# Finer waits at the start of each attention head: sums of squares per slice, and the copy of V in two halves

## The edit

The sum of squares of K's slice s (which writes the bank that V's slice s was read from) waits for the bias addition of V's slice s; before, the first of the four waited for the last of the additions. The copy of V is made as two copies of 1024 columns: the first waits for the first eight transposes, the second for all. Of the first group's scores, the first waits for the first half (it overwrites that half of psA), the second for the second half.

```diff
@@ emit_w_mms: the bias additions
                     inc="DV")
+                dv_qkv_evac_s[(h, wi, s)] = dv_bank_free
@@ emit_mh_mms: the sums of squares
             if which == 1:
                 wait.append(("DV", dv_red_d[(0, s)]))
-            if s == 0 and (which == 1 or h == 0):
+                wait.append(("DV", dv_qkv_evac_s.get(
+                    (h, 2, s), dv_qkv_evac_d[(h, 2)])))
+            elif s == 0 and h == 0:
                 wait.append(("DV", dv_qkv_evac_d[(h, 2)]))
@@ the loop over heads
+        nh = NT // 2
+        pe_vtr_half = 0
         for t in range(NT):
             w = wait if t == 0 else ()
             tgt = p.op("tensor", lambda e, t=t: e.transpose(
                 psA_bf[:, t * 128:(t + 1) * 128], vstage[:, t * 128:(t + 1) * 128],
-                eye_sb[:]), wait=w, inc="PE" if t == NT - 1 else None)
+                eye_sb[:]), wait=w,
+                inc="PE" if t in (nh - 1, NT - 1) else None)
+            if t == nh - 1:
+                pe_vtr_half = tgt
...
-        dv_vch[h] = p.op("vector", lambda e: e.tensor_copy(
-            v_sb[:], psA_bf[:, 0:NT * 128]), wait=[("PE", pe_vtr)], inc="DV")
+        dv_vch_lo[h] = p.op("vector", lambda e, nh=nh: e.tensor_copy(
+            v_sb[:, 0:nh * 128], psA_bf[:, 0:nh * 128]),
+            wait=[("PE", pe_vtr_half)], inc="DV")
+        dv_vch[h] = p.op("vector", lambda e, nh=nh: e.tensor_copy(
+            v_sb[:, nh * 128:NT * 128], psA_bf[:, nh * 128:NT * 128]),
+            wait=[("PE", pe_vtr)], inc="DV")
@@ emit_score
             wait = [("SC", psbuf_last_rd[hb])]
+            split_ok = NT * 128 == 2048
             if j == 0:
-                wait += [("DV", dv_vch[h]), ("DV", dv_qkv_all)]
+                wait.append(("DV", dv_qkv_all))
+                wait.append(("DV", dv_vch_lo[h] if (g == 0 and split_ok)
+                             else dv_vch[h]))
                 if g == 0:
                     wait.append(("DV", dv_mx_d[1]))
+            elif g == 0 and j == 1 and split_ok:
+                wait.append(("DV", dv_vch[h]))
```

More of the change, by code:

```diff
@@ L292, in build_program @@
     dv_vch = {}
+    dv_vch_lo = {}
     gidx = 0
@@ L308, in build_program @@
     dv_qkv_evac_d = {}
+    dv_qkv_evac_s = {}
     pe_w_done_d = {}
```

## The program it belongs to

```python
q = jnp.einsum('bpd,hde->bphe', x, W_Q) + b_Q     # x: layer norm of (8, 2048, 2048)
k = jnp.einsum('bpd,hde->bphe', x, W_K) + b_K
v = jnp.einsum('bpd,hde->bphe', x, W_V) + b_V
scores = jnp.einsum('bqhe,bkhe->bhqk', q, k) / ATTN_SCALE
scores = jnp.where(causal, scores, IGNORE)
attn = jax.nn.softmax(scores, axis=-1)
z = jnp.einsum('bkhe,bhqk->bqhe', v, attn)
out = jnp.einsum('bqhe,hed->bqd', z, W_O) + b_O
```

## Where the time went without the edit

| what | value |
|---|---|
| time, median of 2 runs | 2375.13 us (2374.76 to 2375.5) |
| the profiled execution's own time | 2374.52 us |
| its span on the slowest core | 2372.9 us (8 cores: 2365.8 to 2372.9) |
| TensorE busy (PE) | 1877.4 us, 79% |
| VectorE busy (DVE) | 938.2 us, 40% |
| ScalarE busy (ACT) | 614.0 us, 26% |
| GpSimd busy (POOL) | 240.4 us, 10% |
| copies of V (L573) | 16, median 1225 ns |
| scores (L585) that waited for the copy of V | 27.0 us in 16 waits |
| sums of squares (L486) that waited for V's bias additions | 44.7 us in 15 waits |

### Profiler output for the unedited kernel

How to read it: one execution, slowest core, us unless ns; L and a number is a source line. 1 busy time by engine, 2 the same in 40 slices (tenths; PEclk the granted TensorE clock), 3 DMA queues, 4 the chain that set the end, 5 groups by cost and what they waited for, 6 DMA issues and landing times.

```text
span 2372.9 us, 27278 instructions; the slowest of 8 cores (2365.8 to 2372.9 us)
## 1 busy us (share of the span) xinstructions
PE 1877.4 (79%) x8336; PEld 805.4 (34%) x8336; DVE 938.2 (40%) x1696; ACT 614.0 (26%) x785; POOL 240.4 (10%) x558
## 2 busy tenths in 40 slices
PE   1566887878788796887878878787855899999995
PEld 1232323323233332333323233232323344444442
DVE  3443333333333233332323333333346555555553
ACT  1134041231403214032240412314157211111111
POOL 1001010110101101010110211111011000000000
PEclk9768998989889898998989989898886899999997
DMA  6231212212112130221202142342035133333320
GB/s 157 86 83 21 29 17 22 25 15 30 17 20 28 14 32 12 24 27 14 29 10 29 16 58 26 49 60 39 16 110 197 47 89 89 89 89 89 89 76 40
DMA packets 178474, 119.33 MB, mean 50 GB/s; under 512 B 168100, under 2 KB 168100, under 8 KB 170148
## 3 DMA queue, kind: packets, MB, share of 16 engines
q0 software_dynamic: 107200, 75.51, 18.0%
q1 hardware_dynamic: 71140, 42.07, 7.1%
HBM read 125.97 MB, written 25.17 MB: 64 GB/s over the span
## 4 chain that ended last, share of the span: by engine, by line
PE 65%; ACT 9%; DVE 8%; issue 8%; POOL 4%; DMA 3%; DVEq 2%; ACTq 0%; POOLq 0%; SPq 0%
PE psA L364 10%; PE psB L364 9%; PE psE L672 8%; ACT ptil L599 6%; PE psC L364 5%; PE psA L762 5%; PE psC L871 5%; PE psB L762 5%; PE psC L635 3%; POOL ptil L625 3%; PE psE L871 2%; PE psD L871 2%; PE psD L364 2%; PE psE L364 2%; DMA c<-x 2%
## 5 line engine op out<-in xcount | busy, mean ns | idle before, releaser
L654 DVE TENSOR_TENSOR ptil<-ptil,c 128x512 bf16<-128x512 bf16 x640 | 220.4, 420 | 480.1 <-ACT c L644 474.0
L364 PE MATMUL psA<-arena_a,wbuf 128*128 128x512 bf16 x1024 | 305.0, 385 | 5.0 <-ACT arena_a L276 3.1
L364 PE MATMUL psB<-arena_a,wbuf 128*128 128x512 bf16 x1024 | 303.7, 383 | 2.8 <-ACT arena_a L276 2.8
L672 PE MATMUL psE<-ptil,v 128*128 128x512 bf16 x640 | 188.2, 390 | 52.0 <-DVE ptil L654 52.0
L599 ACT ACTIVATE ptil<-psA,mbias 128x1024 bf16<-128x1024 f32 x160 | 178.3, 1114 | 183.2 <-PE psE L672 78.2
L635 PE MATMUL psC<-ptil,onem_sb 128*128 128x512 bf16 x640 | 182.6, 399 | 52.2 <-POOL ptil L622 25.5
L503 ACT ACTIVATE srow<-srow 1x1 f32<-1x1 f32 x32 | 6.5, 202 | 821.4 <-DVE srow L498 821.4
L625 POOL TENSOR_TENSOR ptil<-ptil,tri_sb 128x128 bf16<-128x128 bf16 x256 | 109.0, 426 | 890.3 <-ACT ptil L599 890.2
L599 ACT ACTIVATE ptil<-psB,mbias 128x1024 bf16<-128x1024 f32 x160 | 177.1, 1107 | 0.0
L585 PE MATMUL psA<-qt,kt 128*128 128x512 bf16 x320 | 109.5, 427 | 78.6 <-ACT ptil L599 51.5
L871 PE MATMUL psC<-arena_a,c 128*128 128x512 bf16 x512 | 153.4, 381 | 16.5 <-DVE c L855 16.5
(11 more groups left out here) (130 smaller groups left out, 2144.4 us busy)
## 6 DMA issues: line engine op xcount, KB each, us to landing
c<-fw POOLq DMA_DIRECT2D x16, 1024.0 KB, 5.9
ptil<-x SPq DMA_DIRECT2D x16, 1024.0 KB, 6.7
out<-wbuf POOLq DMA_DIRECT2D x16, 1024.0 KB, 9.2
wbuf<-wq POOLq DMA_DIRECT2D x16, 512.0 KB, 6.7
wbuf<-wk POOLq DMA_DIRECT2D x16, 512.0 KB, 6.6
c<-x SPq DMA_DIRECT2D x8, 1024.0 KB, 5.1
wbuf<-wv POOLq DMA_DIRECT2D x16, 512.0 KB, 6.5
zs<-c SPq DMA_DIRECT2D x64, 128.0 KB, 1.9
```

The source lines that it names most:

```text
L364: e.matmul(banks[bidx], wslot[sl][:, c * 128:(c + 1) * 128], ln1t3[:, c, s * SLW:(s + 1) * SLW], start=(c == 0), stop=(c == NCH - 1)),
L654: dv_norm[j] = p.op("vector", lambda e, j=j, g=g: e.tensor_tensor(pslot[j], pslot[j], rbc[g % 2], ALU.mult), wait=wait, inc="DV")
L672: pe_av = p.op("tensor", lambda e, j=j, chunks=chunks: e.matmul(psE[:, 0:GQ], v_sb[:, j * 128:(j + 1) * 128], pslot[j], start=(j == 0), st ...
```

## A guess before measuring

The prediction took a serial chain from V's last projection matmul to the first exponential as the bound. Savings of 11 and 16 us made 27 us, about 2348 us, lowered to 2346 us for the clock; range 2331 to 2356 us.

## On the chip

New time over old: 0.9882, so faster.

The changed kernel takes 2347.95 us (median of 7 runs) against 2375.22 us before (6 runs): 0.9882 of the time, 95% interval 0.9869 to 0.9896. That is 28 us less by the ratio, and it lies within 2%.

The account below looks back on a forecast made before the run.

Parts of the forecast that it names:

- The sums of squares wait for their own slice: Before VectorE's first maximum: idle 0.63 and 0.84 us goes, about 0.07 us hand-over stays; 0.75 us in 15 heads, 11 us.
- The copy in halves: Transposes to first exponential: second half ends 0.54 us earlier, first score under it saves 0.43 us; 16 us over 16 heads.
- The clock: TensorE between V's projection and first exponential: shorter pause may keep 2.4 GHz longer, worth up to another 16 us.
- The strongest way to slower: Four scattered matmuls in the pause delay clock recovery; next query group's matmuls slow, 65 us lost, about 2413 us; slower chance 0.02.
- the 0.35 us hand-over: Between the end of V's one copy and the scores: 0.35 us, read from the rows, with no saving forecast on it.

## Afterwards

### Why the prediction was right, and where its terms were off

The main cause is the one that was forecast: in every head a serial chain stands between the last projection of V and the first exponential, nothing else fills it, and two waits in it were longer than the data needed. Making them finer took 12.1 us and 19.7 us out of the chain (8-core means over 15 and 16 heads), and about 4 us came back in the rest of the heads: 28.2 us less span, from 2368.9 to 2340.6 us. The forecast was 27 us from the waits and 2346 us in all; 2347.95 us was measured. Each half of the change was run alone: the finer waits of the sums of squares took 12.1 us out of their stretch and left the copy's within 0.6 us (2369.0 us against 2376.4); the copy in halves took 18.9 us out of its own and left the other within 0.3 us (2360.4 us).

- **The sums of squares wait for their own slice.** Forecast: VectorE loses its idle time before the first maximum, 0.75 us in each of 15 heads, 11 us. The idle time went completely; the maximum begins 2.64 us after V's first bias addition in every head on every core, where it was 3.35 or 3.56 us. That is 0.71 or 0.92 us a head, 0.81 on average, 12.1 us in all. The step was right, its size a little low. It was also not what its own rows give: idle times of 0.63 and 0.84 us less 0.07 us of hand-over make 0.67 us, 10 us in all. No hand-over was left; the maximum's record begins 0.08 us before the record of the last addition ends, so the gain was the idle time and 0.08 us more.

- **The copy in halves.** Forecast: 0.54 us because the second half ends earlier than the whole, and 0.43 us because one score runs under it: 1.0 us, 16 us in all. Measured: 19.7 us. With TensorE at 1.2 GHz throughout, a head's stretch went from 5.09 to 3.92 us, 1.17 us. The two terms are there as forecast, and a third was missed: the score began 0.36 us after the whole copy's end, and the second of the two now begins 0.15 us after the second half's end. The forecast let the 0.35 us hand-over stand. It was no property of the copy. In the old kernel the wait for the copy stood ahead of two more waits of the same score, long fulfilled, and TensorE still went through them one after another once the copy had ended, 0.11 us apart; with the wait for the copy moved to the end and nothing else changed, the gap was 0.14 us.

- **The clock.** Forecast: a shorter pause may keep TensorE at 2.4 GHz for longer, worth up to 16 us, so the estimate was lowered from 2348 to 2346 us. No row gave those 16 us, and the step was wrong in its sign. The clock did hold for longer: from V's first bias addition to the first exponential the half clock (1.2 GHz) shrank from 124 to 70 us in 15 heads. That bought little. Some 20 us of these 54 are only the shorter chain from the transposes on; the rest lay ahead of the transposes, where TensorE waits for VectorE's maxima, and the time from the first maximum to the transposes went from 42.9 to 42.7 us. Even with the clock held at 2.4 GHz up to the first exponential in those 15 heads, by matmuls that nobody reads, the stretch from the transposes fell by only 6.9 us. The heads' rests, from the first exponential on, became 4.1 us longer, with 127 us of half clock in place of 110. The two kernels profiled again on one chip showed 4.9 us. Rests that met no half clock behind their first 8 us are as long in either kernel, 89.2 us before and 89.1 us after; the loss goes with the others, of which there are more (71 of 120, against 22 before).

In these traces the price of the half clock goes with where it falls. In the 8 us after the first exponential a core had 105 us of it before and 108 us after (15 stretches in sum); behind those 8 us it had 5 us before and 18.5 us after (4 and 21 us when both kernels were profiled again). A fit over all 960 stretches of the eight traces gives 0.09 us of time for a microsecond of half clock within those 8 us and 0.31 us for one behind them (it explains 69% of the spread); about 15 us more at 0.31 make an estimate of 4.7 us, which is the size of what came back. A run of the changed kernel with 16 matmuls per head that nobody reads, put into TensorE's pauses ahead of the transposes, agrees from the other side: the half clock in the first 8 us fell from 108 to 71 us, behind them it was 22 us (18.5 and 21 us without those matmuls), and the heads' rests stayed as they were, 1345.3 us. This is a relation across traces and not an isolated cause: no run moved the half clock in the dense part alone. What sets its place from head to head stays open too.

- **The strongest way to slower.** Named was that scattered matmuls would make the clock recover later, 65 us lost. It did not come. Some 4 us were lost behind the chain, but not by that mechanism: with the copy in halves alone, where the sums of squares wait as before, the rests became 4.4 us longer as well, and with one wait merely moved 3.8 us.

So the closeness of the forecast time is partly luck, for errors cancel: the copy's stretch gave 3.7 us more than forecast and the sums of squares about 1 us more, and the rests took back about 4 us where the clock had been hoped to give a couple.

The Trainium skill, "Perfetto Trace Analysis", section "Optimizing Scalar/DVE Operations", says that breaking up instructions may let work be done sooner where VectorE isn't saturated but makes bubbles on other engines. The traces agree: two halves of 0.69 us are 0.16 us more VectorE work than one copy of 1.23 us, and the first exponential comes 1.17 us earlier, some 0.2 us of that by the shorter list of waits.

### What to carry to other kernels

Where one engine hands a large tile to another in a serial stretch, let the waits follow the slices: look for idle time before an instruction whose own input was ready long before, and price it by the rows of that stretch; here 0.75 and 1.0 us per head were forecast, and 0.81 and 1.23 us came. Part of such a gain may be lost again behind the stretch, as the 4 us here, so look at the stretches behind the one that was shortened before believing a small gain: one of 3.5 us was lost entirely. Among several waits of one instruction, put the one that will be fulfilled last at the end: it took 0.2 us off every chain here, though by itself it changed nothing in the kernel's time.

### What the runs showed of the hardware

- The gap between the end of VectorE's copy and the start of the matmul that waits for it was 0.36 us with two fulfilled waits behind that for the copy, 0.25 us with one and 0.14 to 0.15 us with none: about 0.1 us for each wait that is still to be gone through. In the changed kernel both of the latter occur, and the old copy with its wait moved to the end gave 0.14 us too. The traces hold three, two and one semaphore instruction between the copy's end and the score, their starts 0.11 us apart. The Trainium skill, "Perfetto Trace Analysis", section "Identifying Dependency Chains", says that an instruction that waits on several engines may have separate semaphore instructions put ahead of it; the traces agree: those instructions stand there, 51 ns each, ahead of a score that waits on ScalarE and VectorE.

- Sixteen 128x128 transposes took 1.86 us at a granted clock of 0.50 and 1.05 us at 1.00, and still the run that held the clock at 1.00 there, with matmuls nobody reads, was not faster than the changed kernel by more than the intervals (0.9871 of before against 0.9882), though its stretch from the transposes to the first exponential was 6.9 us shorter in sum.

- The 4 us lost behind the chain did not add up: the sums of squares alone, the copy alone, both together and the mere order of waits each lengthened the rest of the heads by 3.8 to 4.4 us in their first traces, however much they had saved before it (12, 19, 32 and 3.5 us).
